# Opening of a split-precision cross-attention kernel: context loads on a second queue, a first weight slice, products grouped by kind

### What is the reference?

```python
# x (1,64,512), ctx (1,6272,512), mask (1,64,6272), all float32
def xattn(query, key, value, mask, wq, wk, wv, wo):   # 32 query heads, 8 key/value heads, width 128
    q = rope(split_heads(query @ wq))                  # 64 tokens
    k = rope(split_heads(key @ wk)); v = split_heads(value @ wv)   # 6272 context rows
    attn = softmax(q @ k.T / sqrt(128) + mask)         # each key head serves 4 query heads
    return (attn @ v) @ wo
x = x + xattn(layernorm(x), ctx, ctx, mask, wq, wk, wv, wo)
x = x + gelu(layernorm(x) @ ((w1 @ w2.T) * sparse_mask) + b2)
x = x + ffn(layernorm(x))    # 4 streams mixed by a 50-step Sinkhorn matrix
```

### What was edited?

- The loads of context tiles 0 to 3 of the first block are issued from ScalarE's queue, as its first instructions, beside SyncE's queue. SyncE's order becomes: x, identity, `stage(0)` (first key weights), context tiles 4 to 6, cosine and sine, `stage(1)` and `stage(2)` (first head's query weights), the query table, `stage(3)` (first value weights), `stage(4)`, `stage(5)`, mask, and the rest as before.
- The first key weight block holds two heads. Its first head (half the columns) is split first on ScalarE and GpSimd, with semaphores of its own; ScalarE splits context tiles 0 to 3 behind it, then the second head, then tiles 4 to 6.
- The first two key pieces of the first head are projected by `pe_project_first`: four hi x hi products, four with the low weights, four with the low context, each kind with its own wait. The number of products is the same.
- Twelve transposes of the identity, whose result is not read, are put on TensorE behind the transposes of x.
- The first value weights are split later on ScalarE (behind three key pieces and the first queries) and on GpSimd (behind the third key piece and the first queries).
- VectorE copies the transposed x before its first low context tile, where it was behind the fourth.

```diff
--- before.py
+++ after.py
@@ -262,6 +262,8 @@
         wo_lo_ready = [sem(f"wo_lo_ready{i}") for i in range(WO_PARTS)]
         acc_hi_ready = sem("acc_hi_ready")
         acc_lo_ready = sem("acc_lo_ready")
+        w_first_hi = sem("w_first_hi")
+        w_first_lo = sem("w_first_lo")
         w_hi_ready = sem("w_hi_ready")
         w_lo_ready = sem("w_lo_ready")
         ctx_hi_ready = sem("ctx_hi_ready")
@@ -338,6 +340,14 @@
         block = ctx.enter_context(nc.Block())
 
 
+        def load_ctx(queue, b, t):
+
+            need(queue, ctx_hi_ready, KT * (b - 1) + t + 1)
+            need(queue, ctx_lo_ready, KT * (b - 1) + t + 1)
+            queue.dma_start(ctx_raw[:, t, :, :],
+                         A["ctxT"][:, bass.ds(b * BK + t * P, P)].rearrange("(c p) n -> p c n", p=P)
+                         ).then_inc(ctx_loaded[t], 16)
+
         @block.sync
         def _(sp):
             def load_stage(n):
@@ -361,14 +371,6 @@
                 sp.dma_start(cos_sb[:, :], A["cosT"][:, bass.ds(b * BK, BK)]).then_inc(rope_loaded, 16)
                 sp.dma_start(sin_sb[:, :], A["sinT"][:, bass.ds(b * BK, BK)]).then_inc(rope_loaded, 16)
 
-            def load_ctx(b, t):
-
-                need(sp, ctx_hi_ready, KT * (b - 1) + t + 1)
-                need(sp, ctx_lo_ready, KT * (b - 1) + t + 1)
-                sp.dma_start(ctx_raw[:, t, :, :],
-                             A["ctxT"][:, bass.ds(b * BK + t * P, P)].rearrange("(c p) n -> p c n", p=P)
-                             ).then_inc(ctx_loaded[t], 16)
-
             def turn_probs(h, i):
 
                 for plane, written, read, done in ((0, plane_hi_ready, pt_hi_ready, hi_turned),
@@ -387,19 +389,17 @@
             sp.dma_start(x_sb[0:TOK, :], A["x"]).then_inc(x_loaded, 16)
             sp.dma_start(ident[:, :], A["ident"]).then_inc(ident_loaded, 16)
             load_stage(0)
-            load_ctx(0, 0)
-            load_ctx(0, 1)
-            load_ctx(0, 2)
-            load_ctx(0, 3)
+            for t in range(4, KT):
+                load_ctx(sp, 0, t)
             load_rope(0)
-            for t in range(4, KT):
-                load_ctx(0, t)
+            load_stage(1)
+            load_stage(2)
             sp.dma_start(qtab[:, :, :], A["qrope"]).then_inc(qtab_loaded, 16)
             load_stage(3)
-            load_stage(1)
-            load_stage(2)
+            load_stage(4)
+            load_stage(5)
             load_mask(0)
-            for n in range(4, 9):
+            for n in range(6, 9):
                 load_stage(n)
             sp.dma_start(x_sb[TOK:P, :], A["x"]).then_inc(x_loaded, 16)
             for dst, src in ((hb_sb, "hbase"), (gate_sb, "gate"), (wb_sb, "wbranch")):
@@ -421,7 +421,7 @@
                     sp.wait_ge(w_lo_ready, HKV)
                     sp.wait_ge(q_projected, 2 * HKV)
                     for t in range(KT):
-                        load_ctx(1, t)
+                        load_ctx(sp, 1, t)
 
             def sp_block(b):
 
@@ -433,7 +433,7 @@
                     for i in range(2):
                         turn_probs(HKV * b + h, i)
                     for t in range(2 * h, min(2 * h + 2, KT)):
-                        load_ctx(b + 1, t)
+                        load_ctx(sp, b + 1, t)
 
             for b in range(1, NB - 1):
                 sp_block(b)
@@ -486,16 +486,36 @@
             nc.tensor.matmul(out, w_hi, x_lo, start=False, stop=False)
             return nc.tensor.matmul(out, w_lo, x_hi, start=False, stop=stop)
 
+        def pe_project_first(pe, i):
+
+            tiles = (i + 1) * KT // 2 + 1 - i
+            cols = slice(i * HB, (i + 1) * HB)
+            out = p_kv[i][:, 0:HB]
+            pe.wait_ge(w_first_hi, 1)
+            pe.wait_ge(ctx_hi_ready, tiles)
+            for c in range(DC):
+                nc.tensor.matmul(out, wk_hi[:, c, 0:DH], ct_hi[:, c, cols], start=(c == 0), stop=False)
+            pe.wait_ge(w_first_lo, 1)
+            for c in range(DC):
+                nc.tensor.matmul(out, wk_lo[:, c, 0:DH], ct_hi[:, c, cols], start=False, stop=False)
+            pe.wait_ge(ctx_lo_ready, tiles)
+            for c in range(DC):
+                last = nc.tensor.matmul(out, wk_hi[:, c, 0:DH], ct_lo[:, c, cols], start=False, stop=(c == DC - 1))
+            last.then_inc(k_projected, 1)
+
         def pe_project_k(pe, b, g, i):
 
             u = UNITS * b + g
             head, half = 2 * g + i // 2, i % 2
             need(pe, v_lo_ready, 4 * (u - 1) + i + 1)
+            if i < 2 and (b, g) == (0, 0):
+                pe_project_first(pe, i)
+                return
             if i < 2 and g == 0:
                 tiles = KT * b + (i + 1) * KT // 2 + 1 - i
                 pe.wait_ge(ctx_hi_ready, tiles)
                 pe.wait_ge(ctx_lo_ready, tiles)
-            if i == 0 and isinstance(b, int) and b == 0:
+            if i == (2 if g == 0 else 0) and b == 0:
                 pe.wait_ge(w_lo_ready, 2 * g + 1)
             cols = slice(half * HB, (half + 1) * HB)
             for c in range(DC):
@@ -646,6 +666,7 @@
             for c in range(DC):
                 last = nc.tensor.transpose(p_o[:, c * TOK:(c + 1) * TOK], xn[:, c * P:(c + 1) * P], ident[0:TOK, 0:TOK])
             last.then_inc(pe_step, 1)
+            keep_awake(12)
 
             for i in range(3):
                 pe_project_k(pe, 0, 0, i)
@@ -801,13 +822,20 @@
                 act.wait_ge(q_rotated, k + 1)
                 nc.scalar.activation(qt_hi[:, k * QC:(k + 1) * QC], rq[:, :], ACT.Copy).then_inc(q_hi_ready, 1)
 
-            w_hi(0)
-            for t in range(KT):
+            for t in range(4):
+                load_ctx(act, 0, t)
+            act.wait_ge(stage_loaded[0], 16)
+            nc.scalar.activation(wk_hi[:, :, 0:DH], stage[0][:, :, 0:DH], ACT.Copy).then_inc(w_first_hi, 1)
+            for t in range(4):
                 ctx_hi(0, t)
+            nc.scalar.activation(wk_hi[:, :, DH:SC], stage[0][:, :, DH:SC], ACT.Copy).then_inc(w_hi_ready, 1)
+            for t in range(4, KT):
+                ctx_hi(0, t)
+            act_k_hi(act, 0, 0, 0)
+            act_k_hi(act, 0, 0, 1)
+            act_k_hi(act, 0, 0, 2)
+            q_hi(0)
             w_hi(1)
-            for i in range(3):
-                act_k_hi(act, 0, 0, i)
-            q_hi(0)
             act_k_hi(act, 0, 0, 3)
             q_hi(1)
 
@@ -949,12 +977,18 @@
             pool.wait_ge(pool_step, 1)
             pool.wait_ge(dve_step, DVE_VAR)
             nc.gpsimd.tensor_tensor(mv[:, 2:3], mv[:, 1:2], mv[:, 3:4], ALU.pow).then_inc(pool_step, 1)
-            w_lo(0)
+            pool.wait_ge(stage_loaded[0], 16)
+            pool.wait_ge(w_first_hi, 1)
+            nc.gpsimd.tensor_tensor(wk_lo[:, :, 0:DH], stage[0][:, :, 0:DH], wk_hi[:, :, 0:DH].bitcast(F32), ALU.subtract
+                                    ).then_inc(w_first_lo, 1)
+            pool.wait_ge(w_hi_ready, 1)
+            nc.gpsimd.tensor_tensor(wk_lo[:, :, DH:SC], stage[0][:, :, DH:SC], wk_hi[:, :, DH:SC].bitcast(F32), ALU.subtract
+                                    ).then_inc(w_lo_ready, 1)
             rotate(0, 0, 0)
             rotate(0, 0, 1)
-            w_lo(1)
             rotate(0, 0, 2)
             rotate_q(0)
+            w_lo(1)
             rotate(0, 0, 3)
             rotate_q(1)
 
@@ -1159,11 +1193,9 @@
                 half_stats(x_sb[0:TOK, :], k, half)
             layer_stats(DVE_VAR)
             normalise(xn, x_sb[0:TOK, :], POOL_RSTD1, DVE_XN)
-            for t in range(4):
-                ctx_lo(0, t)
             dve.wait_ge(pe_step, PE_XNT)
             step(nc.vector.tensor_copy(xnT[:, :, :].rearrange("p c n -> p (c n)"), p_o[:, 0:DC * TOK]), DVE_XNT)
-            for t in range(4, KT):
+            for t in range(KT):
                 ctx_lo(0, t)
             k_rope(0, 0, 0)
             k_rope(0, 0, 1)
```

### What does the profiler show before the change?

How to read it: one execution, slowest core, us unless ns; L and a number is a source line. 1 busy time by engine, 2 the same in 40 slices (tenths; PEclk the granted TensorE clock), 3 DMA queues, 4 the chain that set the end, 5 groups by cost and what they waited for, 6 DMA issues and landing times.

```text
span 1017.8 us, 17202 instructions
## 1 busy us (share of the span) xinstructions
PE 923.4 (91%) x6088; PEld 870.9 (86%) x6088; DVE 758.4 (75%) x1462; ACT 612.4 (60%) x986; POOL 333.5 (33%) x270
## 2 busy tenths in 40 slices
PE   5999999999999999999999999999999999997000
PEld 5999999999999999999999999999999999965000
DVE  6566669766887768787786787876789777775787
ACT  3465657666676667666686666766667668672000
POOL 3463543223333223333323333222333324400201
PEclk9999999999999999999999999999999999999555
DMA  9658574533545434544444433544453653590000
GB/s 287 132 127 164 117 156 81 105 83 67 109 74 97 104 59 89 111 78 85 73 106 85 109 74 67 107 89 92 76 104 69 137 114 86 116 286 6 0 0 5
DMA packets 256866, 99.85 MB, mean 98 GB/s; under 512 B 210448, under 2 KB 248208, under 8 KB 256784
## 3 DMA queue, kind: packets, MB, share of 16 engines
q1 hardware_dynamic: 256784, 98.79, 46.3%
HBM read 47.24 MB, written 0.13 MB: 47 GB/s over the span
## 4 chain that ended last, share of the span: by engine, by line
PE 85%; DVE 8%; POOL 2%; issue 2%; ACT 1%; DMA 1%; SPq 0%; DVEq 0%; POOLq 0%; ACTq 0%
PE p_kv L485 17%; PE p_kv L487 17%; PE p_kv L486 17%; PE p_s L485 5%; PE p_o L487 4%; PE p_o L485 4%; PE p_o L486 4%; PE p_s L487 4%; PE p_s L486 4%; PE p_f L529 2%; DVE tt L1351 2%; DVE sums L1355 2%; PE p_kv L632 1%; PE p_f L553 1%; DVE uu L1358 1%
## 5 line engine op out<-in xcount | busy, mean ns | idle before, releaser
L939 POOL TENSOR_TENSOR rc<-rc,rs 128x448 f32<-128x448 f32 x112 | 131.7, 1176 | 366.7 <-DVE rs L1096 366.7
L486 PE MATMUL p_kv<-wv_lo,ct_hi 128*128 128x256 f32 x784 | 221.8, 283 | 0.0
L485 PE MATMUL p_kv<-wv_hi,ct_hi 128*128 128x256 f32 x784 | 221.8, 283 | 0.0
L487 PE MATMUL p_kv<-wv_hi,ct_lo 128*128 128x256 f32 x784 | 221.8, 283 | 0.0
L944 POOL TENSOR_TENSOR kt_lo<-rc,kt_hi 128x448 fp32r<-128x448 f32 x112 | 152.9, 1365 | 152.5 <-ACT kt_hi L738 152.5
L1112 DVE SCALAR_TENSOR_TENSOR planes<-scores,planes 128x896 f16<-128x896 f32 x112 | 127.5, 1139 | 91.0 <-ACT planes L764 90.2
L485 PE MATMUL p_kv<-ct_hi,wk_hi 128*128 128x448 f32 x448 | 165.6, 370 | 5.1 <-DVE ct_lo L1065 5.1
L487 PE MATMUL p_kv<-ct_hi,wk_lo 128*128 128x448 f32 x448 | 164.9, 368 | 0.0
L486 PE MATMUL p_kv<-ct_lo,wk_hi 128*128 128x448 f32 x448 | 164.7, 368 | 0.0
L1128 DVE CUSTOM_DVE_ANT_0 scores<-p_s,mask_sb,n_run 128x896 f32<-128x896 f32 x112 | 128.7, 1149 | 45.8 <-PE p_s L487 44.4
L485 PEld LDWEIGHTS p_kv<-wv_hi,ct_hi 128*128 128x128 f32 x784 | 150.4, 192 | 0.5
(11 more groups left out here) (169 smaller groups left out, 1740.6 us busy)
## 6 DMA issues: line engine op xcount, KB each, us to landing
ctx_raw<-in_ctxT SPq DMA_DIRECT2D x49, 256.0 KB, 3.7
stage<-in_wq SPq DMA_DIRECT2D x16, 512.0 KB, 7.0
turned<-planes SPq DMA_TRANSPOSE x224, 3.0
cos_sb<-in_cosT SPq DMA_DIRECT2D x7, 448.0 KB, 3.6
sin_sb<-in_sinT SPq DMA_DIRECT2D x7, 448.0 KB, 4.7
mask_sb<-in_mask SPq DMA_DIRECT2D x14, 224.0 KB, 3.7
stage<-in_wk SPq DMA_DIRECT2D x4, 512.0 KB, 3.8
stage<-in_wv SPq DMA_DIRECT2D x4, 512.0 KB, 3.8
```

Of the source, the lines that this page charges most:

```text
L485: nc.tensor.matmul(out, w_hi, x_hi, start=start, stop=False)
L486: nc.tensor.matmul(out, w_hi, x_lo, start=False, stop=False)
L487: return nc.tensor.matmul(out, w_lo, x_hi, start=False, stop=stop)
L939: nc.gpsimd.tensor_tensor(rc[:, i % 2, 0:HB], rc[:, i % 2, 0:HB], rs[:, i % 2, 0:HB], ALU.add).then_inc(k_rotated, 1)
```

### How long did it take before?

| what | us |
|---|---|
| time, median of 3 runs (lowest, highest) | 1020.07 (1017.59, 1020.23) |
| the profiled execution: its own time | 1019.61 |
| the profiled execution: span of the trace | 1017.8 |
| busy: TensorE matmul / weight load | 923.4 / 870.9 |
| busy: VectorE / ScalarE / GpSimd | 758.4 / 612.4 / 333.5 |
| TensorE's share of the chain that ended last | 85% |

### Did it help?

About level: a run takes 0.16% less time than it did.

| | before | changed |
|---|---|---|
| time, median of 19 runs (lowest, highest), us | 1020.02 (1017.52, 1020.47) | 1018.07 (1016.35, 1020.19) |
| ratio to before, 95% interval | | 0.9984 (0.9977 to 0.9991) |
| span of the trace, us | 1017.8 | 1014.8 |

The kernel became faster, by 0.16%, about 1.6 us by the ratio (the medians lie 1.95 us apart). The forecast was 4.3 us, and 1018.07 us lies inside its range of 1013.3 to 1018.4 us, near the slow end; a change of this size counts as no change within 0.3%, where the forecast thought a gain of more than that likelier.

A forecast was written before the change was run, and what follows sets the result against it. The prediction took TensorE to bound the kernel. It summed 2.0 + 1.8 + 1.0 = 4.8 us, took off 0.5 us, and predicted 1015.8 us, 8 times in 10 between 1013.3 and 1018.4; chance of faster 0.68.

The forecast's parts named there:

- The fourth high context tile, which the first products need, at 10.0 us, and the start 2.0 us earlier: First projection: hi x hi products need only that tile, at 10.0 us instead of 10.2, so the first piece starts 2.0 us earlier.
- The faster spacing saves 1.8 us: First projection on TensorE: the twelve transposes bring the faster product spacing, saving about 11 products x 0.16 us, 1.8 us.
- The wait of 1.0 us for the first low queries goes: Before the scores: GpSimd no longer splits the value weights (2.39 us) ahead of the first queries, so TensorE's 1.0 us wait goes.
- 0.5 us off for the later split of the value weights: Deduction of 0.5 us: the value projection may wait for the later value-weight split, and the second piece for tile 6.
- that VectorE can rotate the first key piece at 13 us: First piece done at about 12 to 13 us; VectorE's rotation starts at 13 us, held by low context tiles and sine.
- that time won on TensorE ahead of the scores reaches the end: TensorE waits only twice up to 145 us, 5.1 and 1.0 us, so time won before the first scores arrives almost whole.
- The way to the other side: Opening: queues halve each other's rate, loads land 2 us later, transposes block TensorE until 12 us; 1018.5 us, no change.

### Why the forecast of 4.3 us became 1.6 us

The main cause of the measured gain is the later split of the first value weights on GpSimd, whose 2.4 us now stand behind the first queries and no longer ahead of them. It is worth 1.0 us: between GpSimd's first rotation of a key piece and the third head's query products lie 17.67 us before and 16.71 us after the change, and with this split alone put back into the changed kernel they are 17.69 us. That kernel was no longer faster than the one before: 1020.37 us, ratio 1.0014 (1.0005 to 1.0023). The rest, 0.54 us, is an earlier start of that first rotation, 18.03 us instead of 18.57 us; it goes with the faster spacing of the first products, as the trace without the twelve transposes shows below. Both together are 1.50 us at the third head's query products (36.24 and 34.74 us), a point from which on TensorE hardly waits, and the times gave a ratio of 0.9984 (0.9977 to 0.9991), 1.6 us. That 1018.07 us lies inside the forecast range does not bear out its sum: its two largest terms, 2.0 and 1.8 us, measured 0.35 and 0.81 us. The first failed because the four context loads on ScalarE's queue made the first key weights land 2.8 us later.

**The fourth high context tile, which the first products need, at 10.0 us, and the start 2.0 us earlier: wrong.** The tile was done at 11.54 us, and the first projection began at 11.69 us instead of 12.04 us: 0.35 us. The forecast saw the four tiles start 1.5 us sooner and share the transfer engines with the other queue, but gave the sharing no price for the first key weights, which stand ahead of the tiles in ScalarE's order. From issue to landing these took 4.0, 4.1 and 3.8 us in the three kernels with one queue and 6.8, 6.8, 7.7, 7.1 and 7.9 us in the five with two; x took 2.6 to 2.8 us and 4.3 to 4.7 us. With the four tiles back on SyncE's queue the changed kernel took the weights up at 6.18 us instead of 8.84 us and had its first product at 10.55 us. With the second queue as the only edit, the kernel before became slower, 1023.5 us, ratio 1.0046 (1.0033 to 1.0060). So these four loads on ScalarE's queue are a part of the change that costs: with them the weights needed first were taken up 2.8 to 3.9 us later than in the kernel before. The Trainium skill, "DMA: Bandwidth & Descriptors", section "Issuing engines are not separate DMA queues", says that loads issued by different engines run on the same 16 transfer engines and interleave, and that a second issuer saves only issue time. The traces agree: x, issued at 0.74 us in both kernels, took 4.3 us to land beside the second queue and 2.7 us without it. The queue and the order were not separated, though: in that kernel three of the four tiles were issued at 0.74, 1.19 and 1.74 us, ahead of the first weights at 2.0 us, and no run issued them on ScalarE's queue behind the weights.

**The faster spacing saves 1.8 us: it came in part, and about 0.5 us of it counted.** Products of 448 columns follow each other every 0.37 us at first and every 0.21 us later, and twelve transposes of the identity were to bring the second rate early. In the changed kernel's trace seven products fewer ran at 0.37 us, and from the first product to the first head's query products it took 8.49 us instead of 9.30 us: 0.81 us. Part of this was lost again: the first key piece was done at 15.3 us, while VectorE, whose program has the low parts of all seven context tiles first, was busy with them from 10.07 to 16.14 us; only then could it rotate that piece and release GpSimd. Without the transposes the third head's query products came 0.78 us later, 0.24 us of it because the key weights were taken up that much later in that trace; this leaves 0.5 us for the spacing. That kernel took 1018.46 us, ratio 0.9997 (0.9988 to 1.0006), an interval that overlaps the changed kernel's. Nor is the spacing sure: of five traces with transposes three had the slower spacing for most of the first piece. The Trainium skill, "TensorE: Matmul & The Clock Gate", section "What's actually happening", says that the point of the rise is not tied to the kernel's start and varies between runs of one kernel. The five traces fit that, but they are of five kernels, one each, and do not show it for one kernel.

**The wait of 1.0 us for the first low queries goes: right.** It is gone, and it comes back, 1.0 us, when the value weights are split early. (Two waits that the forecast left out, 0.4 us for the low keys and 0.3 us for a running value of VectorE, are in both traces and play no part.)

**0.5 us off for the later split of the value weights: right in kind, too small.** The value projection starts 2.14 us behind the scores instead of 1.31 us: 0.83 us, and 0.68 us of it is a plain wait for the low value weights.

**The steps that failed as a whole: that VectorE can rotate the first key piece at 13 us, and that time won on TensorE ahead of the scores reaches the end.** VectorE's part of the rotation, which releases GpSimd, began at 16.06 us, 0.5 us earlier than before (16.59 us) and 3.1 us later than forecast. With the four tiles back on SyncE's queue it began at 15.04 us, so these loads explain 1.0 us of the 3.1; there the low context tiles ended at 14.04 us and the first piece, at the slower spacing, was ready only after them. The scores did start 2.40 us earlier, at 29.66 us instead of 32.06 us, but only 1.50 us of this was left at the third head's query products. The forecast relied on TensorE having waited only 1.0 us there. But GpSimd, with ScalarE's short high parts between its instructions, worked without a break from 18.57 us to 31.92 us before and from 18.03 us to 31.66 us after, and TensorE was just 1.0 us away from it. Three kernels whose first product stands at 10.55, 11.69 and 11.94 us, with first rotations at 17.01, 18.03 and 18.76 us, have the same 16.7 us from there to the third head's query products. Any gain larger than TensorE's distance to that chain has to start the chain earlier. With the low value weights computed by VectorE instead, these 16.7 us became 16.3 us, so GpSimd's chain did decide in the changed kernel, where TensorE waited 0.68 us for it, with another limit only 0.4 us behind it. In the kernel without the transposes, whose first product stands at 11.94 us, TensorE came last itself, 0.27 us behind GpSimd: the two paths lie close together.

**The way to the other side**, which the forecast named as its strongest rival, supposed that weights and x land 2 us later, that the transposes hold TensorE up to 12 us, and that only the faster spacing stays, at 1018.5 us. The first part happened (2.8 and 1.6 us), and the time of 1018.07 us is close to it. The transposes ended at 11.24 us, ahead of the fourth high tile (11.54 us), and held nothing up; what remained was 1.0 us from the shorter chain on GpSimd and 0.5 us with the faster spacing. So the time fits this way partly by luck: it named the cost of the second queue rightly, and the source of the remaining gain only in part.

Not settled: how much the second queue costs in the changed kernel. The traces say 1.0 us, the ratios 0.9984 and 0.9979 with overlapping intervals, and the kernel with one queue and sixteen transposes 0.9963 (0.9949 to 0.9976), for which no cause was shown. The split of the first weights by heads and the grouping of products by kind were never taken out alone, and the 3 us by which the ratios of the changed kernel and of the one with the value weights split early differ are 1.0 us in the traced stretch, the rest open.

### What carries over to other kernels?

When the opening is full of loads, ask of each load what it will delay: here the weights needed first came 2.8 to 3.9 us later with four loads on a second queue beside and ahead of them, and at their old time with these loads behind them in one queue. When an engine has waited just 1 us for another that worked without a break, a gain ahead of that wait is worth about 1 us, unless the other engine's chain becomes shorter or starts earlier too; look for what releases its first instruction. Compare short gains at a point that all traces have, because the tail here differed by up to 2 us between traces of kernels that share it.

### What did the runs show of the hardware?

- TensorE's products went back to the slower spacing after a short wait: in the kernel before with four context loads on ScalarE's queue a wait of 1.15 us that ended at 34.42 us was followed by products of 448 columns at 0.37 us, the rate of 1.2 GHz, and the value products behind them took 0.21 us each up to 38.3 us and 0.12 us from then on. The granted clock is 1.00 from 33 to 34 us, 0.50 from 35 to 38 us and 1.00 again from 39 us. After waits of 1.03 us in two other traces they stayed at 0.21 us. What set the two cases apart is not shown.
- The granted clock of the view by stretches does not show the opening: it is 1.00 for 12 to 16 us of the kernel before, where the products stood at 0.37 us, and for 16 to 20 us, where they came down to 0.21 us. There the spacing has to be read.
- Loads issued at the same time do not land at the same time in each trace: the first key weights were taken up between 8.84 and 9.96 us in the five kernels that issue them beside four context tiles on the other queue.
- An element-wise instruction of VectorE took longer beside one of GpSimd: in the kernel before, one low context tile took 2.43 us while GpSimd worked on the first key weights (2.35 us), and a tile without GpSimd beside it took 0.69 us.
